# Causal convolution as accumulating projections over shifted tokens, with x projection to softplus one step earlier

### What is the reference?

```python
h = _rms(hidden_states, input_ln_w)
xz = h @ in_proj_w                      # 128 -> 512
x, z = jnp.split(xz, 2, axis=-1)
xt = jnp.transpose(x, (0, 2, 1))
y = jax.lax.conv_general_dilated(xt, conv_w[:, None, :], window_strides=(1,),
    padding=[(K_CONV - 1, 0)], feature_group_count=D_INNER, ...)
y = y + conv_b[None, :, None]
x = jax.nn.silu(jnp.transpose(y, (0, 2, 1)))
proj = x @ x_proj_w                     # 256 -> 64 + 16 + 16
dt = jax.nn.softplus(_rms(dt_raw, dt_ln_w) @ dt_proj_w + dt_proj_b)
Bm, Cm = _rms(B_raw, b_ln_w), _rms(C_raw, c_ln_w)
# scan over tokens with 16 states, then y * silu(z), output projection, gated feed-forward
```

### What was edited?

The depthwise convolution moves into the input projection. Each of the four taps gets its own copy of the x half of the projection's weights, scaled by that tap, and the four products over `hn`, shifted by 0 to 3 tokens in a zero-padded tile, accumulate in one bank; SiLU reads the bank. The tap operations on VectorE and the two copies on ScalarE are gone. The x projection, its mean squares, the transposes, the delta projection and the softplus each move one step forward. The scaled weights are made once, in the prologue, from a convolution weight loaded to all partitions.

```diff
+        w_conv = part(K * DI).rearrange("p (k d) -> p k d", k=K)
+        hn_pad = part(GB * PAD).rearrange("p (b t) -> p b t", b=GB)
+        hn = hn_pad[:, :, K - 1:PAD]
...
-                (conv_w[:, :, :], io["L0_attn_conv_w"].rearrange("(h p) k -> p h k", p=P)),
+                (w_conv[:, :, :].rearrange("p k d -> p (k d)"), io["L0_attn_conv_w"].partition_broadcast(P)),
...
TensorE
-            def a_in(j, first):
+            def a_in_x(j):
                 pe.wait_ge(s["a_hn"], j + 1)
-                for h in range(2):
-                    c = h if first == A_X else 2 + h
-                    mm(a_take(first + h, j)[:, :], w_in[:, c * P:(c + 1) * P], hn, start=True, stop=True)\
+                for h in range(H):
+                    w = a_take(A_X + h, j)
+                    for k in range(K):
+                        last = mm(w[:, :], w_conv[:, k, h * P:(h + 1) * P], hn_pad[:, :, k:k + S], start=(k == 0), stop=(k == K - 1))
+                    last.then_inc(s[f"a{h}_full"], 1)
+            def a_in_z(j):
+                for h in range(H):
+                    mm(a_take(A_Z + h, j)[:, :], w_in[:, DI + h * P:DI + (h + 1) * P], hn, start=True, stop=True)\
                         .then_inc(s[f"a{h}_full"], 1)
...
                 elif n == 5:
-                    a(a_in, A_X), c(c_dense, 0, 0), c(c_dense, 1, 0), a(a_in, A_Z), total(2)
+                    a(a_in_x), c(c_dense, 0, 0), c(c_dense, 1, 0), a(a_in_z), total(2)
                 elif n == 7:
-                    c(c_dense, 1, 2), c(c_dense, 0, 3), total(2), c(c_dense, 1, 3)
+                    c(c_dense, 1, 2), c(c_dense, 0, 3), total(2), a(a_proj, qa), c(c_dense, 1, 3)
                 elif n == 8:
-                    a(a_proj, qa), c(c_down), total(2)
+                    c(c_down), total(2)
                 elif n == 9:
-                    total(2), c(c_ogt)
+                    a(a_dtbc_t), total(2), c(c_ogt)
                 elif n == 10:
-                    a(a_dtbc_t), total(2)
+                    a(a_dt), total(2)
                 elif n == 11:
-                    a(a_dt), total(2), c(c_n2t), c(c_logit), c(c_back)
+                    total(2), c(c_n2t), c(c_logit), c(c_back)
...
ScalarE
-            def a_xcopy(j):
...
             def a_silu_x(j, q):
-                act.wait_ge(s["a_conv"], j + 1)
-                f(xs_[:, q, :, :].rearrange("p h t -> p (h t)"), conv.rearrange("p h b t -> p (h b t)"), ACT.Silu)\
+                for h in range(H):
+                    filled(act, "a", A_FREED, A_X + h, j)
+                    f(xs_[:, q, h, :], AW[h][:, :], ACT.Silu, bias=conv_b[:, h:h + 1]).then_inc(s["a_silu"], 1)
...
                 elif n == 5:
-                    da(8), a(a_xcopy), c(c_silu_, 0)
+                    da(8), a(a_silu_x, qa), c(c_silu_, 0)
                 elif n == 7:
-                    a(a_silu_x, qa), c(c_silu_, 3)
+                    c(c_silu_, 3)
                     act.preload_act_table_set(EXP_LN)
+                    a(a_proj_copy)
                 elif n == 8:
-                    da(9), a(a_proj_copy), da(10)
+                    da(9), a(a_proj_rs), da(10)
                 elif n == 9:
-                    a(a_proj_rs), c(c_scale), da(11)
+                    c(c_scale), a(a_transposed, qa), da(11)
                 elif n == 10:
-                    a(a_transposed, qa), da(12), c(c_rstd), da(13)
+                    da(12), a(a_soft), c(c_rstd), da(13)
                 elif n == 11:
-                    c(normalised, n2, mv_c, rstd_c, "c", "c_n2"), c(c_h2t), c(c_h2tok), da(14), a(a_soft)
+                    c(normalised, n2, mv_c, rstd_c, "c", "c_n2"), c(c_h2t), c(c_h2tok), da(14)
...
VectorE
+                setup(dve.tensor_tensor(w_conv[:, :, :], w_conv[:, :, :], w_in[:, 0:DI].unsqueeze(1).broadcast_to([P, K, DI]), ALU.mult))
...
-                elif n == 5:
-                    a(a_conv, (0,))
                 elif n == 6:
-                    c(c_dense_product, 1), a(a_conv, (1, 2))
+                    c(c_dense_product, 1)
                 elif n == 7:
-                    c(c_dense_product, 3)
+                    c(c_dense_product, 3), a(a_ms)
                 elif n == 8:
-                    a(a_ms)
-                elif n == 9:
                     a(a_parts)
```

More of the change, by code:

```diff
@@ L45 @@
 WEIGHTS = 16 * 21
-POOL_SETUP, DVE_SETUP = 21, 20
+POOL_SETUP, DVE_SETUP = 21, 21
 IDENT, MODS_A, GATES = 2, 3, 10
-A_LINKS, C_LINKS = 5, 8
+A_LINKS, C_LINKS = 3, 8
 EXP_LN = "natural_log_exp_and_others"
@@ L75, in build @@
             "a0_full", "a1_full", "c0_full", "c1_full",
-            "a_dve", "a_act", "a_mv", "a_rstd", "a_shift", "a_xn", "a_h", "a_sq", "a_ln", "a_rms", "a_hn", "a_xpad", "a_conv",
+            "a_dve", "a_act", "a_mv", "a_rstd", "a_shift", "a_xn", "a_h", "a_sq", "a_ln", "a_rms", "a_hn",
             "a_zs", "a_silu", "a_proj_copy", "a_proj_ms", "a_proj_rs", "a_dtn", "a_dtnt",
@@ L108, in build @@
         neg_a = sb("neg_a", [P, H, NS])
-        conv_w, conv_b = sb("conv_w", [P, H, K]), sb("conv_b", [P, H])
+        conv_b = sb("conv_b", [P, H])
         dt_b, d_skip, d_diag = sb("dt_b", [P, H]), sb("d_skip", [P, H]), sb("d_diag", [P, H, P])
@@ L129, in build @@
         xn = part(GT).rearrange("p (t d) -> p t d", t=TG)
-        sq_a, rms_a, hn = part(GT), part(GT), part(GT)
+        sq_a, rms_a = part(GT), part(GT)
+        w_conv = part(K * DI).rearrange("p (k d) -> p k d", k=K)
         PAD = K - 1 + S
-        xpad = part(H * GB * PAD).rearrange("p (h b t) -> p h b t", h=H, b=GB)
-        conv = part(H * GT).rearrange("p (h b t) -> p h b t", h=H, b=GB)
+        hn_pad = part(GB * PAD).rearrange("p (b t) -> p b t", b=GB)
+        hn = hn_pad[:, :, K - 1:PAD]
         proj_sq = part(TG * XP).rearrange("p (t c) -> p t c", t=TG)
@@ L211, in build @@
         bc_rows = nc.dram_tensor("bc_rows", (2, 2, NS, GT), F32, kind="Internal").ap()
-        A_FREED = [("a_h", 1, 1), ("a_ln", 1, 1), ("a_xpad", 2, 1), ("a_xpad", 2, 2), ("a_zs", 2, 1), ("a_zs", 2, 2),
+        A_FREED = [("a_h", 1, 1), ("a_ln", 1, 1), ("a_silu", 2, 1), ("a_silu", 2, 2), ("a_zs", 2, 1), ("a_zs", 2, 2),
                    ("a_proj_copy", 1, 1), ("a_dtnt", 1, 1), ("a_relu", 2, 1), ("a_relu", 2, 2)]
@@ L545, in a_ssq @@
                 mm(a_take(A_SSQ, j)[:, :], ones[:, :], sq_a, start=True, stop=True).then_inc(s["a1_full"], 1)
-            def a_in(j, first):
+            def a_in_x(j):
                 pe.wait_ge(s["a_hn"], j + 1)
-                for h in range(2):
-                    c = h if first == A_X else 2 + h
-                    mm(a_take(first + h, j)[:, :], w_in[:, c * P:(c + 1) * P], hn, start=True, stop=True)\
+                for h in range(H):
[6 more added lines that the diff above has]
+                    mm(a_take(A_Z + h, j)[:, :], w_in[:, DI + h * P:DI + (h + 1) * P], hn, start=True, stop=True)\
                         .then_inc(s[f"a{h}_full"], 1)
             def a_proj(j, q):
-                pe.wait_ge(s["a_silu"], j + 1)
+                pe.wait_ge(s["a_silu"], H * (j + 1))
                 w = a_take(A_PROJ, j)
@@ L728, in _ @@
                     pe.wait_ge(s["weights_in"], WEIGHTS)
-                elif n == 10:
+                elif n == 9:
                     pe.wait_ge(s["dve_setup"], DVE_SETUP)
@@ L871, in a_silu_x @@
             def a_silu_x(j, q):
-                act.wait_ge(s["a_conv"], j + 1)
-                f(xs_[:, q, :, :].rearrange("p h t -> p (h t)"), conv.rearrange("p h b t -> p (h b t)"), ACT.Silu)\
-                    .then_inc(s["a_silu"], 1)
+                for h in range(H):
+                    filled(act, "a", A_FREED, A_X + h, j)
+                    f(xs_[:, q, h, :], AW[h][:, :], ACT.Silu, bias=conv_b[:, h:h + 1]).then_inc(s["a_silu"], 1)
             def a_proj_copy(j):
@@ L1082, in modulation @@
                 setup(dve.memset(da[:, :, :, :, :], 0.0))
-                setup(dve.memset(xpad[:, :, :, 0:K - 1], 0.0))
+                setup(dve.memset(hn_pad[:, :, 0:K - 1], 0.0))
                 dve.wait_ge(s["weights_in"], WEIGHTS)
+                setup(dve.tensor_tensor(w_conv[:, :, :], w_conv[:, :, :], w_in[:, 0:DI].unsqueeze(1).broadcast_to([P, K, DI]), ALU.mult))
             def weights():
@@ L1130, in a_hn @@
                 dve.wait_ge(s["a_rms"], j + 1)
[L1131 to L1144, removed]
+                dve.scalar_tensor_tensor(hn, h_t[:, q, :].rearrange("p (b t) -> p b t", b=GB), ln_in[:, :],
+                                         rms_a.rearrange("p (b t) -> p b t", b=GB), ALU.mult, ALU.mult).then_inc(s["a_hn"], 1)
             def a_ms(j):
@@ L1416 @@
             a = a.reshape(H, P).T
+        if name == "L0_attn_conv_w":
+            a = a.T.reshape(K * DI)
         a = _np.ascontiguousarray(a)
```

### Where does the old version spend its time?

One profiled execution on the slowest core, in us unless ns is written; L12 is line 12 of the kernel. 1 busy time (PEld: TensorE's weight loads), 2 busy tenths in 40 slices (PEclk: granted clock), 3 DMA queues, 4 the chain that ended last, 5 costly groups with the idle time before them and its releaser, 6 DMA issues.

```text
span 979.9 us, 10532 instructions
## 1 busy us (share of the span) xinstructions
PE 773.2 (79%) x2503; PEld 382.8 (39%) x2504; DVE 724.0 (74%) x895; ACT 472.7 (48%) x844; POOL 396.1 (40%) x275
## 2 busy tenths in 40 slices
PE   5567689779887977897597889768797629898991
PEld 2323234334442433343344434333342415555550
DVE  4499999799969969997999799699961224444445
ACT  4675476637554763766386566635513312222220
POOL 2045554364444444543544454355450232232231
PEclk9678799789887979997999989799899759999996
DMA  8234444243524333442344243424471011111106
GB/s 212 83 103 118 128 111 110 65 108 100 125 60 114 94 111 73 112 110 65 100 105 121 67 126 94 101 86 129 111 212 64 11 38 35 32 33 35 35 22 179
DMA packets 67921, 91.58 MB, mean 93 GB/s; under 512 B 6880, under 2 KB 30768, under 8 KB 67888
## 3 DMA queue, kind: packets, MB, share of 16 engines
q1 hardware_dynamic: 65328, 85.96, 32.7%
q0 software_dynamic: 2560, 5.27, 1.6%
HBM read 82.80 MB, written 8.41 MB: 93 GB/s over the span
## 4 chain that ended last, share of the span: by engine, by line
PE 40%; DVE 27%; issue 15%; ACT 11%; POOL 2%; DMA 2%; SPq 1%; DVEq 1%; ACTq 0%; POOLq 0%
DVE hs L1264 10%; DVE bx L1255 8%; PE bank L752 7%; PE bank L592 6%; PE bank L668 5%; PE bank L766 5%; ACT da L960 3%; PE bank L654 3%; PE bank L582 2%; DVE a_or_experts L1139 2%; PE bx L759 2%; PE bank L552 1%; DVE prod_c L1185 1%; PE bank L634 1%; POOL hc L450 1%
## 5 line engine op out<-in xcount | busy, mean ns | idle before, releaser
L450 POOL TENSOR_TENSOR hc<-hs,bcs 128x1024 f32<-128x1024 f32 x128 | 301.0, 2352 | 385.8 <-DVE bx L1255 384.4
L1264 DVE TENSOR_TENSOR_SCAN hs<-da,bx 128x1024 f32<-128x1024 f32 x128 | 292.4, 2284 | 4.8
L668 PE MATMUL bank<-hc,ident 128*128 128x512 f32 x512 | 266.5, 656 | 32.0 <-POOL hc L450 31.9
L960 ACT ACTIVATE da<-dt,neg_a 128x510 f32<-128x510 f32 x256 | 164.9, 708 | 14.5 <-DVE hs L1264 10.4
L668 PEld LDWEIGHTS bank<-hc,ident 128*128 128x128 f32 x512 | 102.4, 208 | 172.5 <-issue 117.2
L1255 DVE TENSOR_TENSOR bx<-keep,bcs 128x1024 f32<-128x1024 f32 x128 | 157.2, 1228 | 7.2 <-issue 2.4
L1185 DVE TENSOR_TENSOR prod_c<-act_c,bank 128x512 f32<-128x512 f32 x64 | 43.4, 678 | 55.9 <-ACT act_c L922 34.3
L495 POOL DMA_INDIRECT ys_rows<-hs,row_idx x40 | 39.0, 974 | 112.3 <-ACT number L1037 87.1
L922 ACT ACTIVATE act_c<-bank 128x512 f32<-128x512 f32 x64 | 38.2, 597 | 84.7 <-PE bank L592 84.5
L1368 DVE COPY da<-bx 128x512 f32<-128x512 f32 x40 | 27.7, 692 | 58.1 <-PE bx L759 58.0
L1036 ACT ACTIVATE hs<-bx 128x128 f32<-128x128 f32 x40 | 11.1, 277 | 111.7 <-PE bx L748 111.7
(11 more groups left out here) (207 smaller groups left out, 1040.2 us busy)
## 6 DMA issues: line engine op xcount, KB each, us to landing
bcs<-bc_rows SPq DMA_DIRECT2D x128, 512.0 KB, 4.7
a_or_experts<-in_L_ffn_W SPq DMA_DIRECT2D x16, 256.0 KB, 5.9
hs<-xs_rows SPq DMA_DIRECT2D x40, 64.5 KB, 1.8
x_all<-in_L_attn_hidden_states SPq DMA_DIRECT2D x8, 256.0 KB, 5.5
bcs<-in_L_ffn_W SPq DMA_DIRECT2D x8, 256.0 KB, 4.2
keep<-ys_rows SPq DMA_DIRECT2D x8, 256.0 KB, 5.2
out<-x_all SPq DMA_DIRECT2D x8, 256.0 KB, 3.5
ys_rows<-hs,row_idx POOLq DMA_INDIRECT x40, 2.2
```

What stands on the lines that cost most here:

```text
L450: pool.tensor_tensor(hc[:, n % RING_P], hs[:, n % RING_H], bcs[:, n % RING_C, 1].unsqueeze(1).broadcast_to([P, H, GT]), ALU.mult)\
L668: last = mm(Y[h][:, :], ident[:, :], hc[:, n % RING_P, h, :], start=False, stop=(n == NS - 1))
L960: last = f(da[:, n % RING_A, h, :, 1:S], dt[:, q, h, :].rearrange("p (b t) -> p b t", b=GB)[:, :, 1:S], ACT.Exp, scale=neg_a[:, h, n:n + 1])
L1264: dve.tensor_tensor_scan(hs[:, n % RING_H].rearrange("p h t -> p (h t)"), da[:, n % RING_A].rearrange("p h b t -> p (h b t)"), bx[:, :], 0 ...
```

### How long did it take before?

| | |
|---|---|
| median of three runs | 982.51 us (977.93 to 985.74) |
| profiled execution | 981.8 us, span 979.9 us |
| TensorE matmul busy | 773.2 us (79%) |
| VectorE busy | 724.0 us (74%) |
| ScalarE busy | 472.7 us (48%) |
| GpSimd busy | 396.1 us (40%) |
| mean granted TensorE clock | 0.890 |
| chain that ended last | TensorE 40%, VectorE 27%, issue 15%, ScalarE 11% |

### What happened to the run time?

New time over old: 1.0371, so slower.

The changed kernel takes 1020.79 us (median of four runs, 1020.62 to 1022.16), the kernel before, run beside it, 984.12 us (977.93 to 989.68). The ratio is 1.0371, with a 95% interval of 1.0331 to 1.0410: 3.7% slower. The profiled execution took 1022.16 us, its span is 1020.2 us.

What follows compares the result with a forecast made beforehand. In the six middle groups TensorE was taken to set the pace from the scan's gating to the output transposes, without slack. 982.5 + 29 (middle groups) - 5 (first group) + 5 (prologue) gave about 1011; forecast 1009 us, range 994 to 1021.

Steps and rivals of the forecast that it cites:

- TensorE is saturated there and the taps are off the path: Middle groups, scan-result gating to output transposes: TensorE busy all 26.00 us, no slack; VectorE finishes its taps sooner only to wait.
- The added products cost 5.2 us a group: Middle groups, TensorE: six added 512-column projections, twelve records at some 0.43 us, ahead of gate, up and down projections.
- The whole stretch grows by 5.4 us: Middle groups: VectorE's step after the output transposes comes about 5.4 us later, from added products and delta transposes.
- the 0.4 us forecast for the transposes: Middle groups, TensorE: delta transposes, now ahead of the output transposes, add 0.4 us.
- The wait for the GELU shrinks by 1.9 us, and the softplus costs 1.2 to 1.5 us ahead of the second layer norm: Middle groups: moved softplus shortens the GELU wait by at most 1.9 us, costs 1.2 to 1.5 us before layer-norm scale.
- 4.9 us a group in all: Middle groups: net cost after what comes back, about 4.9 us each, 29 us over six.
- The first group gains 5 us: First group, without feed-forward work: paced by VectorE, so it should gain some 5 us.
- The prologue costs perhaps 5 us: Prologue: twelve more projection records, the weight product and the larger load, less the taps, cost perhaps 5 us.
- The way to the other side: Rival: TensorE's queue gives way, 34.7 us of taps gained nearly whole, GELU wait shrinks; about 950 us; over 1% faster 0.12.

### Why the forecast of a slower kernel held, and where its terms missed

The main cause: in each of the six middle groups, between the gating of the scan's result and the residual sum of the feed-forward (the stretch, in what follows), TensorE's list sets the pace, so work added there is paid in full and work taken from VectorE there is worth nothing. In the kernel before, TensorE was busy for all 26.00 us of a 26 us window in this stretch, which takes 40.78 us. Adding only the six extra products to each group of that kernel, with the taps kept, made it 3.5% slower (1018.1 against 985.4 us); the stretch grew by 5.22 us, and 12.4 us more went into the prologue and first group, where the taps now wait for the longer x projection. Cutting only the taps, 23 us of VectorE's busy time, made it 0.6% faster (979.6 us). The prologue and first group became 5.9 us shorter, while the stretch did not shrink (40.78 before, 41.34 us then). Leaving six of the eight products of each group out of the changed kernel brought it back from 1020.8 to 987.0 us, beside 985.4 us of the kernel before, and took 5.05 us off the stretch. With the convolution on TensorE and every step behind it in its former place the kernel took 1011.2 us: of the 3.7% of slowdown 2.9 come with the convolution's move and 0.8 with the steps brought forward.

- **TensorE is saturated there and the taps are off the path.** Right, shown by the first three of those runs. VectorE's idle time ahead of its gating products of the two feed-forwards went from 55.9 us before to 113.5 us in the changed kernel.
- **The added products cost 5.2 us a group.** Right: twelve records at 0.43 us, measured as 5.15 us in the trace, 5.22 us when added alone, and 5.45 us when the taps go as well and all steps behind keep their places (40.78 to 46.23).
- **The whole stretch grows by 5.4 us**, the products' 5.2 and some for the transposes brought forward. Mis-sized: it grew by 7.2 us (40.78 to 48.01). The missed term is the new place of the x projection (the product of the convolved x with its own weights, 16 records), ahead of the last up product. I counted it as a move without cost. But it holds that product back by its own 1.75 us, and VectorE's last gating, the down projection and the scans behind it wait: VectorE's wait rose to 2.51 us, and TensorE got a wait of 0.78 us behind it. Putting only the x projection there, with everything else behind the convolution in its former place, lengthened the stretch by 1.43 us (46.23 to 47.66). The other 0.35 us of the new places, which no run isolates, are near the 0.4 us forecast for the transposes.
- **The wait for the GELU shrinks by 1.9 us, and the softplus costs 1.2 to 1.5 us ahead of the second layer norm.** Roughly right: the part from the routing maximum to the sum of the shared expert, which holds the GELU, shrank by 2.2 us (25.01 to 22.79), and the part ahead of it, with the layer norm, grew by 0.95 us (12.13 to 13.08).
- **4.9 us a group in all.** Low, for the x projection's place above all: 6.2 us, and 37.1 us over six groups instead of 29.
- **The first group gains 5 us.** Wrong in sign. From its first scan to the first gating it took 77.6 us, 2.3 more than the 75.3 before. VectorE does set the pace there: cutting only the taps made this group 2.9 us shorter, and the cut takes 2.9 us of VectorE's busy time from a group (23 us over eight). But the mean squares now stand a step earlier in VectorE's list, before TensorE can deliver, as this timeline of the changed kernel shows (TensorE, then VectorE):

```profile
70.56 7.09 PE L554 MATMUL bank<-a_or_experts 128*128 128x512 f32 x16
77.50 2.06 PE L560 MATMUL bank<-a_or_experts,w_in 128*128 128x512 f32 x4
79.40 5.31 PE L676 MATMUL bank<-hc,ident 128*128 128x512 f32 x12
84.55 1.92 PE L568 MATMUL bank<-w_xp,keep 128*128 128x96 f32 x16
...
87.41 0.42 DVE L1135 TENSOR_REDUCE proj_ms<-a_or_experts 128x4 f32<-128x256 f32 x1 [6.16 <-ACT a_or_experts L877]
```

The kernel before has no wait at this place:

```profile
85.71 0.39 DVE L1148 TENSOR_REDUCE proj_ms<-a_or_experts 128x4 f32<-128x256 f32 x1
```

The 6.16 us of waiting are more than the six taps' 4.5 us. With the convolution on TensorE and the steps behind it back in their former places the wait was 2.50 us and the group took 74.0 us, 1.4 less than before. With the new places and six of the eight products left out the wait was 3.85 us and the group took 75.3 us, no less than before, though the taps were gone.

- **The prologue costs perhaps 5 us.** It cost 3.1 us: the first scan starts at 51.44 instead of 48.34 us. The sixteen records of the convolution took 8.60 us, 0.54 us each, where the eight projection records of before took 6.24 us, 0.78 us each. Both rows start slowly: the first records start 0.85 to 0.98 us apart, three of them in the changed kernel and five of the eight before, and the others come closer, down to the 0.43 us of the middle groups in the longer row. That is the factor between the two clock levels, but the profile's granted clock reads 1.00 over both rows, so the cause of the slow start is not shown.
- **The way to the other side, that TensorE's queue would give way, by banks freed sooner or a clock that stays up in the expert stage, and the taps be gained.** It did not happen. With the taps cut, the freed time came back as waits of 0.2 to 1.2 us in front of VectorE's steps, and what follows the seventh gating, the experts with it, took 318.9 us after 321.0.

By the traces the middle groups were put 8 us too low, the first group 7 us too low and the prologue 2 us too high. Behind the seventh gating the trace is 2 us shorter, as it is in kernels that keep all steps in place (319.0 and 319.3 us), so that is not put down to the change. 1009 us was forecast and 1020.8 measured, at the very top of the range of 994 to 1021: the direction and the mechanism in the middle groups held, the size was about 12 us short, mostly because of steps brought forward that I had taken to be free. The width of the range, and no term of the sum, covered them.

### What carries over to other kernels?

Before shifting work between engines, look at the stretch where it stands and not at the totals: VectorE's 74% and TensorE's 79% of the span hid a 40 us stretch in each group in which only TensorE's list counted. An elementwise operation turned into matmuls in such a stretch costs its full price. Whether it would pay where TensorE waits, as it does around the layer norm, no run here tried. Bringing a step forward in an engine's list delays whatever it overtakes by its own length (1.75 us here), so ask who waits for the overtaken product; and a consumer brought forward with it (here the mean squares) stalls its own engine wherever the producer is late, as in the first group.

### What did the runs show of the hardware that was not expected?

The granted clock reached VectorE by way of short products on TensorE and copies on ScalarE. The eight routing products and four transposes behind them stand among idle times of TensorE of 1 to 3.5 us. They took 1.06 and 0.63 us in the kernel with the convolution on TensorE and the steps behind it in their former places, and 1.59 and 1.09 us in the same kernel with the x projection put ahead of the last up product, a swap some 20 us earlier. The same split occurs within one execution. In the kernel before, the routing products took 1.87 or 1.88 us in five of the six middle groups and 1.06 us in one, though the lists are the same. Two of these groups (timeline; then columns: window, length, busy us of each engine, clock, DMA):

```profile
443.75 1.88 PE L634 MATMUL bank<-w_route,h_t 128*128 128x8 f32 x8 [1.11 <-ACT h_t L944]
533.45 1.06 PE L634 MATMUL bank<-w_route,h_t 128*128 128x8 f32 x8 [1.11 <-ACT h_t L944]
...
443.75:445.63 1.88, 1.88 (x9) 1.88 (x10) 1.85 (x2) 0.00 (x0) 1.38 (x1) 0.50 0.61 158
533.45:534.51 1.06, 1.06 (x10) 1.06 (x11) 1.02 (x2) 0.00 (x0) 0.56 (x1) 1.00 0.51 141
```

At 0.50 of the full 2.4 GHz, so at 1.2 GHz, the products took 1.88 us, at 1.00 they took 1.06. From the routing maximum to the sum of the shared expert the first of these groups took 25.07 us and the second 23.79.

Over the wait for the GELU that follows, the mean granted clock was low in the changed kernel and with former places alike. Former places:

```profile
466.49:475.15 8.66, 6.53 (x23) 2.83 (x23) 2.94 (x14) 8.44 (x12) 2.54 (x2) 0.64 0.34 96
```

and the changed kernel, first from the gating of the scan's result to the residual sum, then from the routing maximum on:

```profile
512.26:559.82 47.56, 45.44 (x121) 20.98 (x122) 35.23 (x33) 27.47 (x48) 18.86 (x9) 0.96 0.35 89
```

```profile
477.57:485.17 7.60, 6.68 (x24) 3.13 (x24) 2.94 (x13) 4.91 (x7) 2.53 (x2) 0.59 0.31 84
```

TensorE ran at 0.96 of the full 2.4 GHz in the dense stretch and at 0.59, mostly at the lower level of 1.2 GHz, right after its waits for layer norm and routing. The Trainium skill, page "TensorE: Matmul & The Clock Gate", section "Why this matters for your kernels", says that idle gaps between bursts of matmuls take the full clock away. The changed kernel's trace agrees: the layer norm leaves TensorE idle for 3.48 us just ahead of the slow part. But the gap just ahead does not settle it: the two groups of the kernel before stand behind the same idle times, 1.89 or 1.88 us and then 1.11 us, and ran at different levels.

For the forecast this means that a small shift of a chain can cost a microsecond more or less in each group than its own length. The swap alone cost 2.7 us a group, of which 1.4 us lie where its products stand and 1.4 us in the part with the routing and the GELU.
